# The opening of a fused retention and ternary FFN kernel: tanh ahead of W1's square sums, W_fc's absolute sum ahead of W2's square sum

## The chip, the cores and the metric

The kernel runs on the 8 cores of one Trainium2 chip. Each core takes 2 of the 16 sequences (2048 tokens) and computes all of the layers for them; the weights are read by every core. There is no traffic between the cores. The metric is the device time of the slowest core in microseconds, as a median over runs.

## What is computed

Cut to what matters (H = 256, F = 1024; `x` is 16 x 1024 x 256):

```python
x0  = layernorm(x)                                   # no weights
sig = sigmoid(x0 @ W_ret + b_ret)
ret = scan(xi = 0.5 * s_t + 0.5 * xi)                # along the sequence
h   = layernorm(x0 + ret) * ln1_scale + ln1_bias
ffn = gelu_tanh(h @ W1 + b1) @ W2 + b2
x   = x + layernorm(h + ffn) * ln2_scale + ln2_bias  # first layer

q(W) = sign(W) * min(round(|W| / mean|W|), 1)        # ternary weights
g   = gelu(layernorm(x) @ q(W_fc).T)
x   = x + (layernorm(g) * ln_w + ln_b) @ q(W_proj).T # second layer
```

## The kernel before

A core's tokens are worked in 4 blocks of 512 (4 tiles of 128). The first layer of block k and the second layer of an earlier block share a step (`step(k)`, k = 0 to 3); `second_layers` ends with the second layers that are left. Matrix products are made in float16 from high and low parts: `w1_hi` is W1 (times `ln1_scale`, scaled by a power of two) rounded to float16, `w1_lo` is the rest, and three products of parts stand for one. The powers of two come from sums of squares of the weights. So before the first block can start, the kernel makes these sums: ScalarE squares a weight and adds up along its rows, TensorE adds over the partitions by a product with ones, VectorE makes the scale. The ternary weights need the sum of the absolute values of W_fc and W_proj, made in the same way.

Each of the five engines has its own instruction stream, written out by hand as a function under `nc.Block()`, and runs it strictly in the order in which it is written. Semaphores (`wait_ge`, `then_inc`) order the engines among themselves. Nothing is scheduled by a planner: moving a line moves the instruction in that engine's queue, and an instruction that waits holds back all that stand behind it on its engine.

The opening is what stands ahead of the loop over `step(k)` in each stream:

- SyncE (`sp`) issues the transfers on one queue: x of block 0 in two halves, W_ret, the first half of W1, x of block 1, the second half of W1, W2, W_fc, the broadcast rows, W_proj. W_fc's issue waits until the first half of W1 has landed.
- GpSimd (`pool`) makes the reciprocal roots of the layer norms (`inverse_root`: variance plus eps, a power of -0.5, the negated mean), normalises the tiles that VectorE doesn't, and makes parts of `w1_lo`.
- ScalarE (`act`): the square sum of W_ret, `wret_hi`, the copies of block 0's transposed `x0` (`x0T_hi`), the square sums of W1's two halves, the tanh of block 0's gates, the square sum of W2, `x0T_hi` of block 1, W1's high parts, the absolute sum of W_fc, the copies of the transposed `xhat` (`xhT_hi`), the absolute sums of W_proj, W2's high parts.
- VectorE (`dve`): statistics of the layer norms, scales, low parts, the scan of block 0, `hs` (the scan's result transposed back, plus `x0`), `hidden_scales` (the scales of the hidden layer) with `b1_full` as its last instruction, which signals `b1_ready`. `b1_ready` releases the first gelu on ScalarE, a part of `w1_lo` on GpSimd and `down_first` on TensorE.
- TensorE (`pe`): warming products on constant data (`keep_warm`), the transposes of `x0`, the gates of block 0, the transposes back of the scan (`retention_back`), the transposes of block 1 (into the ring banks; `x0_of[1]` is the tile `z`), the products of W1 with the layer norm's bias (`bias_products`), the gates of block 1, the sums over the partitions, the transposes of `xhat`. Then `up_first(0, 0)`, the first product with W1.

In the steps, ScalarE makes for each half of W_fc and W_proj a Sign and then a Relu (`below`), which VectorE uses for the ternary weights (`ternary`).

## Time and profile before

| | us |
|---|---|
| median of 3 runs | 206.79 |
| lowest and highest run | 205.62, 208.84 |
| the profiled execution | 208.19 |
| span of its slowest core (core 1), first to last instruction | 206.5 |
| spans of its eight cores | 201.2 to 206.5 |
| TensorE busy (core 1) | 192.2 (93%) |
| GpSimd busy | 168.3 (82%) |
| VectorE busy | 159.8 (77%) |
| ScalarE busy | 146.3 (71%) |

The profiled execution's own time is 1.7 us longer than its span and 1.4 us longer than the median of the runs. Durations are from this one execution. Times within it count from the first instruction of each core. Lines such as L626 are lines of the kernel before. TensorE's transposes are matmuls with the identity; a float32 product appears as two records, so one pair of `bias_products` is 8 records.

### The profile page before, as it was taken

What the parts mean: (1) busy time and instruction counts of PE and PEld (TensorE: products, weight loads), DVE (VectorE), ACT (ScalarE), POOL (GpSimd) and SP (SyncE); (2) the same over time, 40 slices, a digit from 0 to 9 for tenths busy, and PEclk for the clock granted to TensorE, in tenths of its full rate; (3) what the DMA queues carried; (4) which work ended last, traced back from release to release, by engine and by line L of the source; (5) the groups of instructions that cost most, each with busy time, mean ns of one, the idle gap of its engine ahead of it and who ended that gap; (6) DMA issues with size and microseconds to landing.
All of it is one profiled execution on the core that took longest, in us unless ns stands there. A gap on an engine that the chain in (4) does not pass through costs nothing.

```text
span 206.5 us, 3637 instructions; the slowest of 8 cores (201.2 to 206.5 us)
## 1 busy us (share of the span) xinstructions
PE 192.2 (93%) x1301; PEld 130.5 (63%) x1301; DVE 159.8 (77%) x375; ACT 146.3 (71%) x229; POOL 168.3 (82%) x204
## 2 busy tenths in 40 slices
PE   7594999999999999999999999999999999999980
PEld 2243775667745768667865688566866685666670
DVE  0828687999799999799399474956199759987993
ACT  2246579999499856999486472855599998797910
POOL 3616297999896499998999999899979996989872
PEclk9998899999999999999999999999999999999997
DMA  4689900030000300000000000030000000300113
GB/s 135 130 247 356 308 25 0 2 105 2 0 3 0 102 0 3 2 0 0 3 0 0 3 0 0 0 105 0 2 5 2 0 0 3 102 0 0 54 36 116
DMA packets 7569, 9.54 MB, mean 46 GB/s; under 512 B 512, under 2 KB 6912, under 8 KB 7552
## 3 DMA queue, kind: packets, MB, share of 16 engines
q1 hardware_dynamic: 7408, 9.31, 14.6%
q8 instruction: 10, 0.16, 0.3%
q10 hardware_dynamic: 144, 0.02, 0.1%
q14 instruction: 7, 0.06, 0.1%
HBM read 7.22 MB, written 2.10 MB: 45 GB/s over the span
## 4 chain that ended last, share of the span: by engine, by line
PE 42%; POOL 12%; DVE 11%; issue 3%; DVEq 0%; POOLq 0%
PE ring L1227 17%; PE acc L1227 17%; POOL work L459 4%; PE front L1209 2%; PE front L1334 2%; POOL x L387 2%; DVE g2T_lo L1041 2%; POOL h_res L473 2%; DVE bn L929 1%; PE front L1227 1%; POOL h_res L471 1%; DVE work L1027 1%; DVE ret L962 1%; DVE y L1016 1%; POOL xhat L387 1%
## 5 line engine op out<-in xcount | busy, mean ns | idle before, releaser
L688 ACT ACTIVATE ring<-ring,b_full,w_scale 128x512 f32<-128x512 f32 x32 | 23.9, 748 | 19.7 <-PE ring L1227 19.7
L459 POOL TENSOR_TENSOR work<-work,square 128x512 f32<-128x512 f32 x26 | 32.9, 1268 | 2.9
L1227 PE MATMUL acc<-w_hi,g1T_hi 128*128 128x256 f16 x128 | 34.9, 273 | 0.0
L1227 PE MATMUL acc<-w_lo,g1T_hi 128*128 128x256 f16 x128 | 34.9, 273 | 0.0
L1227 PE MATMUL acc<-w_hi,g1T_lo 128*128 128x256 f16 x128 | 34.9, 273 | 0.0
L1123 DVE SCALAR_TENSOR_TENSOR g1T_lo<-ring,part_inv,g1T_hi 128x512 f16<-128x512 f32 x32 | 23.5, 737 | 9.7 <-ACT g1T_hi L692 9.7
L1041 DVE SCALAR_TENSOR_TENSOR g2T_lo<-ring,gate_col,g2T_hi 128x512 f16<-128x512 f32 x32 | 23.8, 745 | 4.6 <-ACT square L677 3.1
L1227 PE MATMUL ring<-xhT_hi,w_lo 128*128 128x512 f16 x64 | 24.2, 379 | 0.0
L1227 PE MATMUL ring<-xhT_hi,w_hi 128*128 128x512 f16 x64 | 24.2, 379 | 0.0
L655 ACT ACTIVATE ring<-ring 128x512 f32<-128x512 f32 x32 | 19.1, 596 | 5.5 <-PE ring L1227 5.5
L722 ACT ACTIVATE g2T_hi<-ring,gate_col 128x512 f16<-128x512 f32 x32 | 22.0, 687 | 1.1
L692 ACT ACTIVATE g1T_hi<-ring,part_inv 128x512 f16<-128x512 f32 x32 | 22.0, 688 | 1.0
L1227 PE MATMUL acc<-qproj,g2T_hi 128*128 128x256 f16 x96 | 22.1, 272 | 0.0
L1227 PE MATMUL acc<-qproj,g2T_lo 128*128 128x256 f16 x96 | 22.1, 273 | 0.0
L1027 DVE TENSOR_TENSOR work<-ring,work 128x512 f32<-128x512 f32 x28 | 19.1, 682 | 0.1
L1227 PE MATMUL ring<-xhT_lo,w_hi 128*128 128x512 f16 x64 | 19.0, 379 | 0.0
L1227 PE MATMUL ring<-w_raw,qfc 128*128 128x512 f16 x64 | 16.0, 379 | 0.0
L677 ACT ACTIVATE square<-ring 128x512 f32<-128x512 f32 x27 | 15.9, 590 | 0.0
L1227 PEld LDWEIGHTS acc<-w_hi,g1T_hi 128*128 128x128 f16 x128 | 12.5, 98 | 4.2 <-issue 0.5
L1227 PEld LDWEIGHTS acc<-w_lo,g1T_hi 128*128 128x128 f16 x128 | 12.5, 98 | 3.7
L1202 PE MATMUL acc<-warm 128*128 128x512 f16 x37 | 12.6, 484 | 1.4 <-POOL warm L356 1.4
L1227 PEld LDWEIGHTS acc<-w_hi,g1T_lo 128*128 128x128 f16 x128 | 12.5, 98 | 1.5
(234 smaller groups left out, 484.5 us busy)
## 6 DMA issues: line engine op xcount, KB each, us to landing
x_in<-x_dram SPq DMA_DIRECT2D x3, 512.0 KB, 5.0
out_dram<-y SPq DMA_DIRECT2D x6, 256.0 KB, 2.2
w_raw<-L_attn_W_dram SPq DMA_DIRECT2D x2, 512.0 KB, 7.8
x<-L_attn_W_dram SPq DMA_DIRECT2D x1, 1024.0 KB, 12.8
wfc_raw<-L_ffn_W_fc_dram SPq DMA_DIRECT2D x1, 1024.0 KB, 11.7
wproj_raw<-L_ffn_W_proj_dram SPq DMA_DIRECT2D x2, 512.0 KB, 9.4
rows<-rows_dram SPq DMA_DIRECT2D x1, 640.0 KB, 7.9
x_in<-x_dram SPq DMA_DIRECT2D x2, 256.0 KB, 4.2
```

Source lines behind the costliest of these rows:

```text
L387: last = pool.tensor_scalar(dst[:, t], src[:, t], neg_mean[n][:, t:t + 1], rstd[n][:, t:t + 1], ALU.add, ALU.mult)
L459: pool.tensor_tensor(total, total, square[:, square_home(b, c)], ALU.add).then_inc(sq_added, 1)
L655: act.activation(g[:], g[:], ACT.Gelu, scale=1.0 / NORM_SCALE).then_inc(gelu2, 1)
L677: act.activation(dst, ring[c % NG][:], ACT.Square).then_inc(squared, 1)
L688: act.activation(g[:], g[:], ACT.Gelu_apprx_tanh, bias=b1_full[:, c:c + 1], scale=w1_scale[:, 0:1]).then_inc(gelu1, 1)
L692: act.activation(g1T_hi[:, c], g[:], ACT.Copy, scale=part_inv[:, S_GELU:S_GELU + 1])\
L722: act.activation(g2T_hi[:, c], ring[c % NG][:], ACT.Copy, scale=gate_col[:, c:c + 1])\
L1027: dve.tensor_tensor(total, ring[c % NG][:], total, ALU.add).then_inc(g_added, 1)
L1041: dve.scalar_tensor_tensor(g2T_lo[:, c], ring[c % NG][:], gate_col[:, c:c + 1], g2T_hi[:, c], ALU.mult, ALU.subtract).then_inc(g2_lo, 1)
L1123: dve.scalar_tensor_tensor(g1T_lo[:, c], ring[c % NG][:], part_inv[:, S_GELU:S_GELU + 1], g1T_hi[:, c], ALU.mult, ALU.subtract).then_inc(g ...
L1202: pe.matmul(bank, warm[:, 0:P], warm[:], start=True, stop=True)
L1227: mm = pe.matmul(dst, lhsT, rhs, start=first and n == 0, stop=last and n == len(parts) - 1, **kw)
```

## The change

Only the opening and the ternary weights are touched.

- ScalarE: `gates_tanh(0)` moves ahead of the square sums of W1. Behind these stands now the absolute sum of W_fc, then `x0T_hi` of block 1 and W1's high parts, and W2's square sum behind them.
- SyncE: x of block 1 is issued ahead of both halves of W1.
- TensorE: the gates are taken in two pieces, `gates_by_high` (both products that need only `x0T_hi`) and `gates_by_low`. Those of block 1 stand, with pairs of bias products between them, ahead of the transposes of `xhat`; their low pieces stand behind. The sums over the partitions of W1 are now products with the squared `ln1_scale` (`w1_totals`) in place of three small instructions of VectorE. The sum of W2 and the last bias products come behind the low pieces. There are fewer warming products (29 in place of 37), and block 0's transposes go to the ring banks.
- VectorE and GpSimd: for block 0, the variance plus eps and the negated mean of two layer norms are made by VectorE (`root_inputs`), so that GpSimd only takes the power. W1's root and scales stand together, behind `hs`.
- Ternary weights: `signs` makes sign(w + t) in one pass, and VectorE takes the minimum of it and (w > t). The Relu passes and the negated threshold go.

```diff
 # sync
-            weight(w1_raw[:, 0:1], W1[0:P, :], "W1_0")
             load(1)
+            weight(w1_raw[:, 0:1], W1[0:P, :], "W1_0")
             weight(w1_raw[:, 1:2], W1[P:2 * P, :], "W1_1")
 # scalar
-            high_parts(0, x0T_hi, x0_transposed, x0_hi)
-            for kc in range(KC):
-                act.wait_ge(loaded[f"W1_{kc}"], 16)
-                act.activation(w1_junk[:, kc], w1_raw[:, kc], ACT.Square, accum_out=w1_sq[:, kc:kc + 1])\
-                    .then_inc(sums_w1, 1)
+            high_parts(0, x0T_hi, x0_transposed, x0_hi, ring_banks(0))
             act.wait_ge(ret_scaled, 2)
             gates_tanh(0)
+            for kc in range(KC):
+                w1_squares(kc)
+            abs_sums_fc()
+            high_parts(1, x0T_hi, x0_transposed, x0_hi, ring_banks(0))
+            act.wait_ge(w1_scaled, 1)
+            for kc in range(KC):
+                act.activation(w1_hi[:, kc], w1_raw[:, kc], ACT.Copy, scale=w1_inv[:, kc:kc + 1])\
+                    .then_inc(w1_hi_done, 1)
             act.wait_ge(loaded["W2"], 16)
             act.activation(w2_junk, w2_raw.rearrange("p c n -> p (c n)"), ACT.Square,
                            accum_out=sq_sum[:, S_W2:S_W2 + 1]).then_inc(sums_w2, 1)
-            high_parts(1, x0T_hi, x0_transposed, x0_hi, ring_banks(0))
-            act.wait_ge(w1_scaled, 2)
-            for kc in range(KC):
-                act.activation(w1_hi[:, kc], w1_raw[:, kc], ACT.Copy, scale=w1_inv[:, kc:kc + 1])\
-                    .then_inc(w1_hi_done, 1)
-            abs_sums_fc()
             high_parts(0, xhT_hi, xh_transposed, xh_hi, ring_banks(2))
...
-                act.activation(dst, flat, ACT.Sign, bias=nthr[:, n:n + 1], scale=-1.0).then_inc(signs_done, 1)
-                act.wait_ge(signs_done, 2 * n + half + 1)
-                act.activation(dst, dst, ACT.Relu).then_inc(below_done[n], 1)
+                act.activation(dst, flat, ACT.Sign, bias=thr[:, n:n + 1]).then_inc(signs_done[n], 1)
 # vector
+            root_inputs("x")
             small_columns()
+            normalise(0, x0, x_in[:, 0], "x", x0_first, X0_BY_VECTOR)
             retention_root()
-            normalise(0, x0, x_in[:, 0], "x", x0_first, X0_BY_VECTOR)
...
-            w1_squares()
             scan(0)
-            w1_root()
-            residual_in(0, w1_scales)
+            residual_in(0, w1_root_and_scales)
+            root_inputs("h")
             hidden_sums()
...
                 dve.scalar_tensor_tensor(flat_dst, flat, thr[:, n:n + 1], scratch[n][:, half * F:(half + 1) * F],
-                                         ALU.is_gt, ALU.subtract).then_inc(ternary_done, 1)
+                                         ALU.is_gt, ALU.min).then_inc(ternary_done, 1)
 # tensor
+            def gates_by_high(b, m):
+                cols_m = slice(m * P, (m + 1) * P)
...
+                for kc in range(KC):
+                    if m == 0:
+                        pe.wait_ge(x0_hi, nth(b, KC, kc + 1))
+                    products(front[m][:], ((wret_hi[:, kc, cols_m], x0T_hi[:, kc]),), first=kc == 0, last=False)
...
+                for kc in range(KC):
+                    products(front[m][:], ((wret_lo[:, kc, cols_m], x0T_hi[:, kc]),), first=False, last=False)
...
                     if k == 0 and c == ABS_TOTALS_AT:
+                        pe.wait_ge(w2_scaled, 1)
                         pe.wait_ge(sums_abs, 3)
...
             pe.wait_ge(x0_ready, 2)
             transposes(x0_of[1], x0_transposed, ring_banks(0))
-            for c in range(BIAS_FIRST, FC, 3):
-                keep_warm(WARM_RET)
-                bias_products(c, c + 3)
-            keep_warm(WARM_SUMS)
-            gates(1, (0,))
-            pe.wait_ge(sums_w2, 1)
-            over_partitions(w2_sums, sq_sum[:, S_W2:S_LNB + 1], totals_w2)
+            for m in range(KC):
+                bias_products(1 + 2 * m, 1 + 2 * (m + 1))
+                pe.wait_ge(hs_ready, m + 1)
+                gates_by_high(1, m)
+            bias_products(FC - 3, FC - 2)
+            keep_warm(WARM_XHAT)
             pe.wait_ge(xhat_first, 1)
             pe.wait_ge(xhat_ready, 1)
             transposes(xhat, xh_transposed, ring_banks(2))
-            keep_warm(WARM_XHAT)
-            gates(1, (1,))
+            for m in range(KC):
+                gates_by_low(1, m)
+            pe.wait_ge(sums_w2, 1)
+            over_partitions(w2_sums, sq_sum[:, S_W2:S_LNB + 1], totals_w2)
+            bias_products(FC - 2, FC)
```

How the instructions stand, at three places. A row is line, operation, what it writes and reads, size, and what it waits for.

ScalarE's queue in the opening, before, from the square sums of W1 (`y,w1_sq<-w1_raw`) to the copies of the transposed `xhat`; `front0` and `front1` are the gates, `x1` is where W2 lies.

```order
L753 ACTIVATE y,w1_sq<-w1_raw 128x1024 [waits loaded_W1_0]
L753 ACTIVATE y,w1_sq<-w1_raw 128x1024 [waits loaded_W1_1]
L621 ACTIVATE front0<-front0,bret_half,ret_scale 128x512 [waits gates_ready,ret_scaled]
L621 ACTIVATE front1<-front1,bret_half,ret_scale 128x512 [waits gates_ready]
L758 ACTIVATE g2T_hi,sq_sum<-x1 128x2048 [waits loaded_W2]
L616 ACTIVATE x0T_hi<-ring0 128x512 [waits x0_transposed]
L616 ACTIVATE x0T_hi<-ring1 128x512 [waits x0_transposed]
L763 ACTIVATE w1_hi<-w1_raw,w1_inv 128x1024 [waits w1_scaled]
L763 ACTIVATE w1_hi<-w1_raw,w1_inv 128x1024
L626 ACTIVATE work,abs_sum<-wfc_raw 128x2048 [waits loaded_W_fc]
L616 ACTIVATE xhT_hi<-ring2 128x512 [waits xh_transposed]
L616 ACTIVATE xhT_hi<-ring3 128x512 [waits xh_transposed]
```

The same stretch of ScalarE's queue in the change.

```order
L631 ACTIVATE front0<-front0,bret_half,ret_scale 128x512 [waits gates_ready,ret_scaled]
L631 ACTIVATE front1<-front1,bret_half,ret_scale 128x512 [waits gates_ready]
L657 ACTIVATE y,w1_sq<-w1_raw 128x1024 [waits loaded_W1_0]
L657 ACTIVATE y,w1_sq<-w1_raw 128x1024 [waits loaded_W1_1]
L636 ACTIVATE work,abs_sum<-wfc_raw 128x2048 [waits loaded_W_fc]
L626 ACTIVATE x0T_hi<-ring0 128x512 [waits x0_transposed]
L626 ACTIVATE x0T_hi<-ring1 128x512 [waits x0_transposed]
L772 ACTIVATE w1_hi<-w1_raw,w1_inv 128x1024 [waits w1_scaled]
L772 ACTIVATE w1_hi<-w1_raw,w1_inv 128x1024
L775 ACTIVATE g2T_hi,sq_sum<-x1 128x2048 [waits loaded_W2]
L626 ACTIVATE xhT_hi<-ring2 128x512 [waits xh_transposed]
L626 ACTIVATE xhT_hi<-ring3 128x512 [waits xh_transposed]
```

The tanh (`front`) moved up by two places. The absolute sum of W_fc moved from behind W1's high parts to ahead of block 1's `x0T_hi`, and W2's square sum from ahead of `x0T_hi` to behind W1's high parts.

SyncE's queue of transfers before, from W_ret on.

```order
L313 DMA wret_raw<-L0_attn_W_ret_dram 128x2x256
L313 DMA w1_raw<-L0_attn_W1_dram 128x1024 [waits x_first1]
L310 DMA x_in<-x_dram 128x4x256
L313 DMA w1_raw<-L0_attn_W1_dram 128x1024
L313 DMA x1<-L0_attn_W2_dram 128x8x256 [waits loaded_W_ret]
L313 DMA wfc_raw<-L0_ffn_W_fc_dram 128x2x1024 [waits loaded_W1_0]
L329 DMA rows<-rows_dram 128x1280 [waits loaded_W1_1]
```

And in the change.

```order
L316 DMA wret_raw<-L0_attn_W_ret_dram 128x2x256
L313 DMA x_in<-x_dram 128x4x256 [waits x_first1]
L316 DMA w1_raw<-L0_attn_W1_dram 128x1024 x2
L316 DMA x1<-L0_attn_W2_dram 128x8x256 [waits loaded_W_ret]
L316 DMA wfc_raw<-L0_ffn_W_fc_dram 128x2x1024 [waits loaded_W1_0]
L332 DMA rows<-rows_dram 128x1280 [waits loaded_W1_1]
L316 DMA wproj_raw<-L0_ffn_W_proj_dram 128x4x256 x2
```

x of block 1 (`x_in`) moved ahead of W1. What the issue of W_fc waits for stands one transfer further back.

TensorE before, between the last bias products and the transposes of `xhat`.

```order
L1220 MATMUL acc1<-cols,w1_raw 128x1 x6
L1202 MATMUL acc0<-warm 128x512 x3
L1227 MATMUL front0<-x0T_hi,wret_hi 128x512 [waits x0_lo]
L1227 MATMUL front0<-x0T_lo,wret_hi 128x512
L1227 MATMUL front0<-x0T_hi,wret_lo 128x512
L1227 MATMUL front0<-x0T_hi,wret_hi 128x512 [waits x0_lo]
L1227 MATMUL front0<-x0T_lo,wret_hi 128x512
L1227 MATMUL front0<-x0T_hi,wret_lo 128x512
L1214 MATMUL acc1<-sq_sum,ones 128x3 [waits sums_w2]
L1209 MATMUL ring2<-ident,xhat 128x128 [waits xhat_ready,xhat_first]
L1209 MATMUL ring2<-ident,xhat 128x128 x3
L1209 MATMUL ring3<-ident,xhat 128x128 x4
```

TensorE in the change, from the first pair of bias products behind the transposes of block 1 to those of `xhat`.

```order
L1255 MATMUL acc1<-cols,w1_raw 128x1 x4
L1262 MATMUL front0<-x0T_hi,wret_hi 128x512 [waits x0_hi,hs_ready]
L1262 MATMUL front0<-x0T_hi,wret_hi 128x512 [waits x0_hi]
L1262 MATMUL front0<-x0T_hi,wret_lo 128x512 x2
L1255 MATMUL acc1<-cols,w1_raw 128x1 x4
L1262 MATMUL front1<-x0T_hi,wret_hi 128x512 [waits hs_ready]
L1262 MATMUL front1<-x0T_hi,wret_hi 128x512
L1262 MATMUL front1<-x0T_hi,wret_lo 128x512 x2
L1255 MATMUL acc1<-cols,w1_raw 128x1 x2
L1217 MATMUL acc0<-warm 128x512
L1224 MATMUL ring2<-ident,xhat 128x128 [waits xhat_ready,xhat_first]
L1224 MATMUL ring2<-ident,xhat 128x128 x3
```

Before, one chunk of block 1's gates stood ahead of the transposes of `xhat` and waited for `x0T_lo`. Now the high pieces of both chunks stand there, wait for `x0T_hi`, and have pairs of bias products between them.

## Rows read from the trace of the kernel before

**Rows 1.** Cores: span and mean granted clock of TensorE, cores 0, 1, 5.

```profile
core 0: 201.2 us, clock 0.993
...
core 1: 206.5 us, clock 0.985
...
core 5: 205.6 us, clock 0.976
```

**Rows 2.** Timeline, VectorE, `b1_full` on cores 0, 1, 5: start, duration, engine, line, operation.

```profile
28.41 0.17 DVE L875 TENSOR_TENSOR b_full<-acc,cols 128x8 f32<-128x8 f32 x1
...
33.80 0.17 DVE L875 TENSOR_TENSOR b_full<-acc,cols 128x8 f32<-128x8 f32 x1
...
32.79 0.17 DVE L875 TENSOR_TENSOR b_full<-acc,cols 128x8 f32<-128x8 f32 x1
```

**Rows 3.** The page's 40 slices of core 1's span, busy tenths of TensorE.

```profile
PE   7594999999999999999999999999999999999980
```

**Rows 4.** Timeline, ScalarE, core 1; in brackets the idle time before, and its releaser.

```profile
16.59 1.06 ACT L753 ACTIVATE y<-w_raw 128x1024 f32<-128x1024 f32 x1 [3.21 <-DMA w_raw<-L_attn_W_dram]
...
17.64 1.40 ACT L621 ACTIVATE front<-front,bret_half,ret_scale 128x512 f32<-128x512 f32 x2
...
26.90 1.91 ACT L626 ACTIVATE work<-wfc_raw 128x2048 f32<-128x2048 f32 x1
...
30.24 1.09 ACT L616 ACTIVATE xhT_hi<-ring 128x512 f16<-128x512 f32 x2 [1.35 <-PE ring L1209]
```

**Rows 5.** Timeline, ScalarE, core 5, from W2's square sum to the copies of `xhat`.

```profile
19.69 1.92 ACT L758 ACTIVATE g2T_hi<-x 128x2048 f32<-128x2048 f32 x1 [1.50 <-DMA x<-L_attn_W_dram]
...
21.60 1.07 ACT L616 ACTIVATE x0T_hi<-ring 128x512 f16<-128x512 f32 x2
22.56 2.19 ACT L763 ACTIVATE w_hi<-w_raw,w_inv 128x1024 f16<-128x1024 f32 x2
24.64 1.91 ACT L626 ACTIVATE work<-wfc_raw 128x2048 f32<-128x2048 f32 x1
...
29.35 1.09 ACT L616 ACTIVATE xhT_hi<-ring 128x512 f16<-128x512 f32 x2 [2.71 <-PE ring L1209]
```

**Rows 6.** Timeline, SyncE's issues: W_fc and the rows on core 1, W_fc on core 5.

```profile
10.98 0.37 SPq L313 DMA_DIRECT2D wfc_raw<-L_ffn_W_fc_dram  x1
16.58 0.34 SPq L329 DMA_DIRECT2D rows<-rows_dram  x1
...
11.71 0.37 SPq L313 DMA_DIRECT2D wfc_raw<-L_ffn_W_fc_dram  x1
```

**Rows 7.** Transfers: KB, us from issue to landing; core 1 twice, then core 5.

```profile
wfc_raw<-L_ffn_W_fc_dram SPq DMA_DIRECT2D x1, 1024.0 KB, 11.7
...
rows<-rows_dram SPq DMA_DIRECT2D x1, 640.0 KB, 7.9
...
wfc_raw<-L_ffn_W_fc_dram SPq DMA_DIRECT2D x1, 1024.0 KB, 12.0
```

**Rows 8.** TensorE, core 1: bias products and transposes (timeline), four products (chain of waits).

```profile
24.52 1.40 PE L1220 MATMUL acc<-cols,w_raw 128*128 128x1 f32 x12
...
58.95 1.09 PE L1209 MATMUL front<-ident,x 128*128 128x128 f32 x8 [0.47 <-POOL x L387]
...
86.47 0.86 PE ring L1227 x4
```

**Rows 9.** Stretches: length, busy us of PE, PEld, DVE, ACT, POOL, PEclk, DMA; cores 1, 1, 5.

```profile
16.00:19.40 3.40, 1.16 (x10) 1.16 (x11) 2.45 (x11) 2.46 (x4) 1.94 (x4) 0.97 1.02 349
19.40:22.70 3.30, 3.30 (x12) 1.74 (x13) 1.71 (x5) 2.00 (x2) 1.68 (x4) 0.52 0.94 312
...
24.90:28.30 3.40, 3.40 (x11) 1.17 (x11) 2.91 (x6) 1.74 (x2) 3.20 (x5) 0.50 0.81 277
```

More of the change, by code:

```diff
@@ L265, in stat1_at, with from_vector @@
             return {1: STAT1_FIRST_AT, LAST: STAT1_LATE_AT}.get(k, STAT1_AT)
+        def from_vector(n, b):
+            return b == 0 and n in ("x", "h")
         def store_tiles(b):
@@ L368, in inverse_root @@
             def inverse_root(n, b):
+                if from_vector(n, b):
+                    pool.wait_ge(eps_added[n], 1)
+                    pool.tensor_tensor(rstd[n][:], var_eps[n][:], expo[:], ALU.pow).then_inc(rs_done[n], 1)
+                    pool.wait_ge(negated[n], 1)
+                    pool.wait_ge(rs_done[n], 1)
+                    return
                 if n == "g":
@@ L633, in abs_sums_proj, with signs @@
                                ACT.Abs, accum_out=abs_sum[:, 1 + half:2 + half]).then_inc(sums_abs, 1)
-            def below(n, half):
+            def signs(n, half):
                 if (n, half) == (0, 0):
-                    act.wait_ge(nthr_ready, 1)
+                    act.wait_ge(abs_read, 1)
                 raw = (wfc_raw, wproj_raw)[n]
@@ L704, in step @@
                         gates_tanh(k + 1)
-                    if (k, c) in BELOW_AT:
-                        below(*BELOW_AT[k, c])
+                    if (k, c) in SIGNS_AT:
+                        signs(*SIGNS_AT[k, c])
                     if c == GATES_AT and gates_in(k):
@@ L1228, in products, with gates_by_low @@
                 return mm
+            def gates_by_high(b, m):
+                cols_m = slice(m * P, (m + 1) * P)
+                if (b, m) == (0, 0):
+                    pe.wait_ge(wret_hi_done, 1)
+                for kc in range(KC):
+                    if m == 0:
+                        pe.wait_ge(x0_hi, nth(b, KC, kc + 1))
+                    products(front[m][:], ((wret_hi[:, kc, cols_m], x0T_hi[:, kc]),), first=kc == 0, last=False)
+                if (b, m) == (0, 0):
+                    pe.wait_ge(wret_lo_done, 1)
+                for kc in range(KC):
+                    products(front[m][:], ((wret_lo[:, kc, cols_m], x0T_hi[:, kc]),), first=False, last=False)
+            def gates_by_low(b, m):
+                for kc in range(KC):
+                    if m == 0:
+                        pe.wait_ge(x0_lo, nth(b, KC, kc + 1))
+                    mm = products(front[m][:], ((wret_hi[:, kc, m * P:(m + 1) * P], x0T_lo[:, kc]),),
+                                  first=False, last=kc == KC - 1)
+                mm.then_inc(gates_ready, 1)
             def gates(b, chunks=range(KC)):
@@ L1240, in gates, with retention_back @@
                     mm.then_inc(gates_ready, 1)
-            def retention_back(b, between=0):
+            def retention_back(b, between=None):
                 for j in range(2):
@@ L1246, in retention_back @@
                         if j == 0:
-                            if m > 0:
-                                keep_warm(between)
+                            if m > 0 and between is not None:
+                                between()
                             pe.wait_ge(scan_ready, nth(b, KC, m + 1))
@@ L1507, in _ @@
             transposes(xhat, xh_transposed, ring_banks(2))
-            keep_warm(WARM_XHAT)
-            gates(1, (1,))
+            for m in range(KC):
+                gates_by_low(1, m)
+            pe.wait_ge(sums_w2, 1)
+            over_partitions(w2_sums, sq_sum[:, S_W2:S_LNB + 1], totals_w2)
+            bias_products(FC - 2, FC)
             for k in range(BLOCKS):
```

104 lines of the change are left out of this document (60 added, 44 removed).

## The prediction

> **What bounds the kernel now.** I read the spans of the eight cores first, then the timelines of each core's opening, then the transfers. The cores differ by 5 us although they run the same program [rows 1]. The instruction that writes `b1_full` (the last of the setup on VectorE, which signals `b1_ready`) starts at 28.41 on core 0, 33.80 on core 1 and 32.79 on core 5 [rows 2]. Subtracted from the three spans this leaves 172.8, 172.7 and 172.8 us. So everything behind `b1_ready` takes the same time on every core, and a core's time is decided by when it gets there. The kernel's time is that of the core that gets there last, here core 1. The slices of the page say why: TensorE is busy to nine tenths or more in every slice from the fifth to the last but two, and below that only in the opening [rows 3]. Behind the opening the change does little, so the question is how far it moves the latest `b1_full`.
>
> Walk back from there. `b1_full` starts 3.56 us (core 1) and 3.44 us (core 5) after ScalarE begins to copy the transposed `xhat` out of PSUM (`xhT_hi`: 30.24 and 29.35) [rows 2, 4, 5]. On core 1 what comes ahead of that hangs on W1: ScalarE sat 3.2 us for the second half of W1, began its square sum at 16.59, and only behind it, at 17.64, took the tanh of the gates, which the scan, `hs`, the statistics and `xhat` all need [rows 4]. W_fc is not waited for: it was issued at 10.98 and took 11.7 us, so it landed at 22.7, and ScalarE read it at 26.90 [rows 4, 6, 7].
>
> **The change, on ScalarE.** The tanh now stands ahead of the square sums of W1, so the wait for W1 no longer holds the gates. That takes away the wait of core 1. But the second edit puts another in its place. The absolute sum of W_fc now stands ahead of the copies of the second block (`x0T_hi`), of W1's high parts, and of W2's square sum, and all of them stand ahead of `xhT_hi` in one in-order queue. From the landing of W_fc, `xhT_hi` therefore needs at least: the absolute sum, 1.91; the two copies, 0.96; the high parts, 2.08; W2's square sum, 1.91. These are the steps from start to start on core 5 (19.69 to 21.60, to 22.56, to 24.64; the two sums have the same 128x2048 form and I give both 1.91) [rows 5]. With 0.04 to get going they make 6.9 us.
>
> **When W_fc lands.** On core 1 at 10.98 + 11.7 = 22.7, on core 5 at 11.71 + 12.0 = 23.7 [rows 6, 7]. Its issue waits for the first half of W1, which the change puts behind x(1) in the queue, so it is issued later. I take the landing as unchanged: the bytes ahead of it are the same and W_fc only follows them. The row that speaks for it is that of the broadcast rows: issued as late as 16.58 they landed 7.9 us later, at 24.5, which is 1.8 us behind W_fc [rows 6, 7]. An issue at that time was early enough to keep the stream going. The bounds: no later at all, or later by the whole delay of the issue. That is at most 16.59 - 10.98 = 5.6 us on core 1, since the first half of W1 still stands ahead of the second, whose landing starts the row at 16.59 [rows 4, 6].
>
> So `xhT_hi` starts at 23.7 + 6.9 = 30.6 on core 5 (29.35 before) and at 29.6 on core 1 (30.24 before). Core 1 gains 0.6, core 5 loses 1.25 and becomes the last. Its `b1_full` is at 30.6 + 3.44 = 34.05, the span 34.05 + 172.8 = 206.85: 0.35 us more than before.
>
> **What TensorE adds.** Until `x0T_hi` is there TensorE has nothing to do. On core 5 of before the transposes of the second block were done when ScalarE was free at 21.60 [rows 5]; in the change they are no later, and one pair of bias products follows (8 records of 1.40/12 us, 0.93 [rows 8]). From 22.5 at the latest until the first copy of `x0T_hi` (23.71 + 1.91 + 0.55 = 26.2) TensorE stands still, 3.7 us or more. Core 1 of before shows what that leads to: TensorE was busy for 1.16 of the 3.40 us from 16.0, and in the 3.3 us after them the granted clock was 0.52, that is 1.2 instead of 2.4 GHz; core 5 had such a stretch of 3.4 us at 0.50 [rows 9]. Behind the second copy (26.75) the way to `xhT_hi` on TensorE is: three gate products (0.65, three quarters of 0.86), 8 records of bias (0.93), four gate products (0.86), 4 records of bias (0.47), one warming product (0.22, a quarter of 0.86) and four transposes (0.55, half of 1.09): 3.7 us at full clock [rows 8]. That ends at 30.4, just hidden by ScalarE's 30.6. With the first 3.3 us after the standstill at half clock, from 26.2 to 29.5, it loses half of the 2.75 us that fall into this way, 1.4 us, of which 0.2 are hidden: +1.2. If all of it ran at half clock it would end at 34.1: +3.5. I take 1.2, since both stretches in the rows ended after 3.3 and 3.4 us, and keep 0 and 3.5 as bounds.
>
> The Trainium skill (TensorE: Matmul & The Clock Gate, "HAM oscillation — how this bites in real kernels") describes bursts of matmuls that wait for a transfer in between and begin again at the low clock each time. Core 1's stretch agrees. By that rule the second burst here starts at 1.2 GHz, which is what the sum above charges from the rows; without it the sum would be 206.85.
>
> **The other edits**, each taken at nothing. The statistics' small steps move from GpSimd to VectorE, x(1) is fetched first, and W1's sums over the partitions go to TensorE by two kinds of products: all of this ends well ahead of 26 us, and the wait for W_fc hides it. It would count only if that wait were gone. At most it could be worth what the fastest core shows, below. The wait for `w2_scaled` ahead of the absolute totals comes two `up_first` (2.6 us) after the start of the step, later than `w2_scaled`, which is 0.2 us ahead of `b1_full`: nothing waits. The four Relu passes that go, and one VectorE instruction, lie in steps 0 and 1, where TensorE waits for GpSimd and not for ScalarE (0.47 us at 58.95 [rows 8]). GpSimd's chain from `b1_ready` is untouched, so I take 0, with that 0.47 as the most it could give.
>
> **Sum.** 206.5 + 0.35 + 1.2 = 208.0 us of span, +1.5. The profiled execution took 208.19 for its span of 206.5 and would become 209.7. The median of the runs is 206.79, 1.4 below that execution, and with +1.5 it becomes 208.3. By the bounds of the clock it is 207.1 to 210.6.
>
> **Rivals.** A, the opening gets faster. If W_fc lands early enough not to be waited for, every core opens as the one with the earliest data does: core 0's `b1_full` at 28.41 against 33.80, 5.4 us less, 201.1 us of span and 201.4 in the median. It decides itself at the landing on the last core: at 23.3 us the change breaks even if the clock stays up, at 19.2 it is 2% faster. For it: the execution shown is slower than the median, and the transfers differ by several us between cores. Against it: when W_fc is late, W1 is late too, and before gained just as much from early data.
>
> B, W_fc lands later by the delay of its issue. With 5.6 us on core 1 the landing is at 28.3, `xhT_hi` at 35.2, `b1_full` at 38.8, the span 211.5: +5.0, 211.8 in the median. For it: fewer bytes stand in the queue when it is issued. Against it: the broadcast rows.
>
> C, TensorE's clock stays up: only the wait moves, 207.1. For it: before's cores 1 and 5 had their slow stretches at different places of the program, so it isn't fixed where one falls. Against it: the standstill is longer than any that the rows show.
>
> That the change does not do what it says is no rival: the order of the instructions shows the tanh ahead and W_fc's sum in its new place.
>
> **How the numbers follow.** The forecast (a wait for W_fc and a slow stretch, 207.5 to 210) gets 0.55, C 0.15, A 0.17, B 0.13. The predicted time is the forecast's, 208.3. About 2% is what a measurement of this kernel can tell from no change, so faster begins below 202.65 and slower above 210.9. A reaches past 202.65 only with nearly its whole price: 0.08. B passes 210.9 in more than half of its cases and the forecast hardly ever: 0.10. The rest, 0.82, is within 2%. The range of 205.0 to 210.4 leaves out most of A (about 0.1) and the worse part of B and of the slow clock (about 0.1).
>
> **What would show it.** ScalarE idle until W_fc lands, directly ahead of its absolute sum, on the slowest core, and from there `x0T_hi`, the high parts, W2's sum and `xhT_hi` without a gap or with one for TensorE. TensorE still for 4 us or more in the twenties, and a granted clock of 0.5 behind it. The span minus the start of `b1_full` again 172.8. The tanh right behind the gates on every core. It is wrong if ScalarE finds W_fc there when it gets to it, if the landing has moved by more than 1 us, or if the stretch behind `b1_full` has changed by more than half a us.

## The result, and the profile after

The changed kernel takes 212.62 us (median; 212.3 to 213.28), the kernel before in the same comparison 207.81 us. The ratio is 1.025, with a 95% interval of 1.019 to 1.031: slower, though the interval leaves open whether by more than 2%. Ratios here and below are taken over undisturbed executions of both kernels, so they are not always the quotient of the medians. The forecast was 208.3 with a range of 205.0 to 210.4, so the result lies outside the range, on the high side. It also lies above the 210.9 from which the prediction counted the change as slower; that case was given 0.10 and was put down to a late landing of W_fc, which is not what happened.

The profiled execution took 212.3 us for a span of 210.5 us; the sum of the forecast gave 209.7 for a span of 208.0. Spans and mean granted clocks of the fastest and the slowest core, to be held against [rows 1]:

```profile
core 0: 205.1 us, clock 0.978
...
core 5: 210.5 us, clock 0.956
```

Every core of the changed kernel is above 205 us; before, two were near 201. The start of the instruction that writes `b1_full` (`b_full` in the rows) on cores 0 and 5, which answers to [rows 2]; the last row is the wait for the absolute sums that follows it:

```profile
32.07 0.17 DVE L885 TENSOR_TENSOR b_full<-acc,cols 128x8 f32<-128x8 f32 x1
...
37.11 0.17 DVE L885 TENSOR_TENSOR b_full<-acc,cols 128x8 f32<-128x8 f32 x1
39.51 0.16 DVE L890 TENSOR_SCALAR thr<-acc 128x2 f32<-128x2 f32 x1 [2.23 <-PE acc L1440]
```

205.1 - 32.07 = 173.0 and 210.5 - 37.11 = 173.4, where it was 172.8 before; the other cores lie between 173.0 and 173.5. So 0.2 to 0.7 us a core are lost behind `b1_full`, and the rest of the loss is made ahead of it. ScalarE of core 5 from the squares of W1 on, against [rows 5] (`y<-w_raw`: squares of W1; `g2T_hi<-x`: W2's square sum; `work<-wfc_raw`: W_fc's absolute sum):

```profile
13.39 0.75 ACT L631 ACTIVATE front<-front,bret_half,ret_scale 128x512 f32<-128x512 f32 x1 [0.48 <-PE front L1262]
14.07 1.05 ACT L657 ACTIVATE y<-w_raw 128x1024 f32<-128x1024 f32 x1
...
23.34 1.91 ACT L636 ACTIVATE work<-wfc_raw 128x2048 f32<-128x2048 f32 x1 [6.93 <-DMA wfc_raw<-L_ffn_W_fc_dram]
...
25.24 1.06 ACT L626 ACTIVATE x0T_hi<-ring 128x512 f16<-128x512 f32 x2
26.20 2.18 ACT L772 ACTIVATE w_hi<-w_raw,w_inv 128x1024 f16<-128x1024 f32 x2
28.28 1.90 ACT L775 ACTIVATE g2T_hi<-x 128x2048 f32<-128x2048 f32 x1
...
33.04 0.60 ACT L626 ACTIVATE xhT_hi<-ring 128x512 f16<-128x512 f32 x1 [2.77 <-PE ring L1224]
```

The tanh is right behind the gates now and no wait for W1 stands ahead of it. But ScalarE stands 6.93 us for W_fc; all eight cores do this, for 2.32 us or more. W2's sum ends at 30.27 and `xhT_hi` comes 2.77 us later, because TensorE has not transposed `xhat` yet; this second wait is 2.76 or 2.77 us on every core. W_fc's issue and transfer on core 5, against [rows 6, 7]:

```profile
13.93 0.38 SPq L316 DMA_DIRECT2D wfc_raw<-L_ffn_W_fc_dram  x1
```

```profile
wfc_raw<-L_ffn_W_fc_dram SPq DMA_DIRECT2D x1, 1024.0 KB, 9.4
```

It was issued 2.2 us later than before and took 2.6 us less. It landed at 23.3, where 23.7 was forecast. TensorE of core 5 meanwhile:

```profile
19.45 0.95 PE L1255 MATMUL acc<-cols,w_raw 128*128 128x1 f32 x8
25.96 1.01 PE L1262 MATMUL front<-x0T_hi,wret_hi 128*128 128x512 f16 x2 [5.57 <-ACT x0T_hi L626]
26.77 1.06 PE L1262 MATMUL front<-x0T_hi,wret_lo 128*128 128x512 f16 x2
27.62 1.71 PE L1255 MATMUL acc<-cols,w_raw 128*128 128x1 f32 x8
29.19 1.01 PE L1262 MATMUL front<-x0T_hi,wret_hi 128*128 128x512 f16 x2
...
30.85 0.85 PE L1255 MATMUL acc<-cols,w_raw 128*128 128x1 f32 x4
31.56 0.59 PE L1217 MATMUL acc<-warm 128*128 128x512 f16 x1
31.94 1.92 PE L1224 MATMUL ring<-ident,xhat 128*128 128x128 f32 x8
```

It stands 5.57 us and then works without a gap, but eight bias records take 1.71 instead of 0.95 us and the transposes 1.92 instead of 1.09 [rows 8]. Stretches of core 5 (length, busy us of PE, PEld, DVE, ACT, POOL, granted clock, DMA share, GB/s), against [rows 9]:

```profile
20.00:24.00 4.00, 0.40 (x4) 0.31 (x3) 1.44 (x11) 0.67 (x1) 2.79 (x4) 0.65 0.94 241
24.00:28.00 4.00, 2.04 (x7) 1.10 (x7) 2.15 (x5) 4.00 (x6) 0.00 (x0) 0.50 0.48 163
28.00:32.00 4.00, 4.00 (x17) 2.89 (x17) 1.31 (x3) 2.27 (x3) 3.46 (x4) 0.50 0.00 0
32.00:36.00 4.00, 4.00 (x22) 3.11 (x20) 1.87 (x6) 2.70 (x5) 0.00 (x0) 0.64 0.00 0
36.00:40.00 4.00, 4.00 (x25) 2.31 (x25) 1.54 (x9) 3.48 (x6) 2.64 (x4) 1.00 0.00 0
```

The clock fell at about 21.2, 0.8 us after TensorE had stopped, and is back only between 32 and 36. With two levels, 0.5 and 1.0, a mean of 0.64 means that 2.9 of these 4 us were at the low one, so it came back at about 34.9, 8.9 us after TensorE had resumed. On the eight cores, read in the same way, this took 7.1 to 9.3 us. The two rows of the page, TensorE's busy tenths and its granted clock in 40 slices of core 5's span, against [rows 3]:

```profile
PE   7778099999999999899999999999999999999980
...
PEclk9999556999999999999999999999999999999995
```

### The profile page after: what moved, and what is told of

Its sections match the earlier page's. It is cut to its first block, busy times and chain, and to the rows that moved or that the text cites. A ratio compares the mean times of both kernels' runs of the same rounds, so it can differ in the third digit from the quotient of the medians.

```text
span 210.5 us, 3623 instructions; the slowest of 8 cores (205.1 to 210.5 us)
## 1 busy us (share of the span) xinstructions
PE 192.8 (92%) x1299; PEld 132.0 (63%) x1299; DVE 158.7 (75%) x374; ACT 142.5 (68%) x225; POOL 166.6 (79%) x200
## 4 chain that ended last, share of the span: by engine, by line
PE 41%; POOL 12%; DVE 11%; issue 3%; DVEq 0%; POOLq 0%
PE ring L1262 17%; PE acc L1262 17%; POOL work L468 4%; PE front L1224 2%; PE front L1392 2%; POOL x L396 2%; DVE g2T_lo L1056 2%; POOL h_res L482 2%; DVE bn L937 1%; PE front L1262 1%; POOL h_res L480 1%; DVE work L1042 1%; DVE ret L977 1%; DVE y L1031 1%; POOL xhat L396 1%
## 5 line engine op out<-in xcount | busy, mean ns | idle before, releaser
L1262 PE MATMUL acc<-w_lo,g1T_hi 128*128 128x256 f16 x128 | 34.9, 273 | 0.0
L1262 PE MATMUL acc<-w_hi,g1T_hi 128*128 128x256 f16 x128 | 34.9, 273 | 0.0
L1262 PE MATMUL acc<-w_hi,g1T_lo 128*128 128x256 f16 x128 | 34.9, 273 | 0.0
L1138 DVE SCALAR_TENSOR_TENSOR g1T_lo<-ring,part_inv,g1T_hi 128x512 f16<-128x512 f32 x32 | 23.3, 736 | 9.6 <-ACT g1T_hi L705 9.6
L412 POOL TENSOR_TENSOR w_lo<-y,w_hi 128x256 f16<-128x256 f32 x6 | 4.6, 793 | 10.9 <-DVE b_full L885 5.7
```

What stands on the lines that cost most here:

```text
L412: pool.tensor_tensor(w1_lo[:, kc, cut], w1_product[:, kc, cut], w1_hi[:, kc, cut], ALU.subtract)\
L1138: dve.scalar_tensor_tensor(g1T_lo[:, c], ring[c % NG][:], part_inv[:, S_GELU:S_GELU + 1], g1T_hi[:, c], ALU.mult, ALU.subtract).then_inc(g ...
L1262: mm = pe.matmul(dst, lhsT, rhs, start=first and n == 0, stop=last and n == len(parts) - 1, **kw)
```

## The experiments

The theory after this reading: ScalarE's new order makes it wait for W_fc; TensorE, which needs `x0T_hi`, stands still meanwhile; and its clock then stays low for most of the way to `b1_full`. The rivals: TensorE's own new order is what costs (R1); the order of the transfers is (R2); the clock stays low for its time whatever TensorE does, so that only the standstill counts (R3). "Before" is always that of the same comparison.

**The clock alone.** Wide filler products (`keep_warm`, 512 columns on constant data) on TensorE while it would stand:

```diff
                 bias_products(1 + 2 * m, 1 + 2 * (m + 1))
+                if m == 0:
+                    keep_warm(25)
```

> The changed kernel with 25 warming products between the first pair of bias products and the gates of block 1, where TensorE stands still for 5.6 us on the slowest core; nothing else is changed, so ScalarE waits for W_fc as before. Theory (the wait for W_fc, made worse by a TensorE that resumes at half clock): the granted clock stays at 1.0 through the twenties, ScalarE's idle time of 2.8 us ahead of xhT_hi goes, b1_full comes 3.4 us after xhT_hi in place of 4.1, and the stretch behind b1_full is 172.8 again in place of 173.4: about 4 us less than the change, 208.6. Rival 1 (the wait alone is the loss, the clock costs nothing): no difference, 212.6. Rival 2 (the new order of TensorE's own work is the loss): no difference either, or slower by the 5.4 us of warming products.

Measured: 208.32 us, ratio to before 1.002 (0.997 to 1.007). The changed kernel alone stood at 1.025, so the low clock carries about 4 of the 4.8 us by which it is slower than before. Core 0, the slowest here, still waits for W_fc; ScalarE and stretches:

```profile
23.27 1.91 ACT L636 ACTIVATE work<-wfc_raw 128x2048 f32<-128x2048 f32 x1 [5.66 <-DMA wfc_raw<-L_ffn_W_fc_dram]
...
30.10 1.07 ACT L626 ACTIVATE xhT_hi<-ring 128x512 f16<-128x512 f32 x2
```

```profile
20.00:24.00 4.00, 4.00 (x24) 2.10 (x24) 1.72 (x12) 0.73 (x1) 3.07 (x4) 1.00 0.99 310
24.00:28.00 4.00, 4.00 (x24) 2.19 (x23) 2.21 (x6) 4.00 (x6) 0.00 (x0) 1.00 0.75 253
28.00:32.00 4.00, 4.00 (x32) 3.27 (x31) 2.52 (x7) 4.00 (x6) 3.47 (x4) 1.00 0.01 5
```

W_fc is read at nearly the same time as on core 5 above, but `xhT_hi` follows after 6.83 us and not 9.70, and the clock is 1.00 through the openings of all eight cores.

**The two sums put back.** W2's square sum ahead of `x0T_hi`, W_fc's absolute sum behind W1's high parts, as before; everything else as changed:

```diff
-            abs_sums_fc()
+            act.wait_ge(loaded["W2"], 16)
+            act.activation(w2_junk, w2_raw.rearrange("p c n -> p (c n)"), ACT.Square,
+                           accum_out=sq_sum[:, S_W2:S_W2 + 1]).then_inc(sums_w2, 1)
             high_parts(1, x0T_hi, x0_transposed, x0_hi, ring_banks(0))
...
-            act.wait_ge(loaded["W2"], 16)
-            act.activation(w2_junk, w2_raw.rearrange("p c n -> p (c n)"), ACT.Square,
-                           accum_out=sq_sum[:, S_W2:S_W2 + 1]).then_inc(sums_w2, 1)
+            abs_sums_fc()
```

> The changed kernel with only the two sums put back where they stood before: W2's square sum ahead of block 1's x0T_hi, W_fc's absolute sum behind W1's high parts. Theory: nothing waits for W_fc any more, ScalarE waits for W2 instead, which lands some 3 us earlier; x0T_hi near 21.6 on a slow core in place of 25.2, TensorE stands still for under 2 us, xhT_hi near 27: span about 204 to 205, median about 206, 6 us less than the change and 1 to 2 less than before. Rival 2 (TensorE's new order): stays above 210. Rival 3 (x(1) ahead of W1 in the queue): stays above 210.

Measured: 208.79 us, ratio 1.005 (1.000 to 1.011). The loss is gone, but the gain that was expected is not there. W2's sum holds `x0T_hi` as well, and TensorE stands, up to 2.56 us on core 4, and loses the clock:

```profile
22.27 1.01 PE L1262 MATMUL front<-x0T_hi,wret_hi 128*128 128x512 f16 x2 [2.56 <-ACT x0T_hi L626]
```

Seven cores lost it, for 3 to 10 us. Core 7 did not stand for `x0T_hi` and kept it, and its span is 200.1 us against 207.0 of core 4.

**Both sums last.** `x0T_hi` and W1's high parts straight behind W1's squares, then W2's sum, then W_fc's:

```diff
-            abs_sums_fc()
             high_parts(1, x0T_hi, x0_transposed, x0_hi, ring_banks(0))
...
             act.wait_ge(loaded["W2"], 16)
             act.activation(w2_junk, w2_raw.rearrange("p c n -> p (c n)"), ACT.Square,
                            accum_out=sq_sum[:, S_W2:S_W2 + 1]).then_inc(sums_w2, 1)
+            abs_sums_fc()
```

> The changed kernel with both sums behind: x0T_hi and W1's high parts directly behind W1's square sums, then W2's square sum, then W_fc's absolute sum. Theory: no weight but W1 is waited for ahead of x0T_hi, TensorE never stands still for long, and W_fc has landed when it is read; xhT_hi near 25.5 to 26.5 on the slow cores, b1_full near 29.5, span about 202 to 203, median about 204: better than before and than the run with the sums put back. Rival 2 or 3: stays above 210.

Measured: 204.62 us, ratio 0.988 (0.978 to 0.997): faster than before, with TensorE's order and the order of the transfers exactly as in the changed kernel. So R1 and R2 are not what costs. The profiled execution took 209.15 us, the other three 203.97 to 204.88. In it seven cores kept the clock and have spans of 201.8 to 202.8 us; core 5 stood 1.62 us for W1's second half, lost the clock and took 207.4.

This run also tells the price of the place of one sum. It differs from the changed kernel in the place of W_fc's sum alone and takes 8.0 us less (204.62 against 212.62). With the fillers, which kept the clock, 4.3 of these came back; the other 3.7 go with the wait for W_fc that is still there. Against before, the rest of the change, with W2's sum in its late place, is then worth 1.2%. Which part of it gains this was not tested one by one.

**W_fc earlier.** In SP's queue W_fc ahead of W2, ScalarE's order as in the changed kernel:

```diff
             sp.wait_ge(loaded["W_ret"], 16)
-            weight(w2_raw, W2, "W2")
+            weight(wfc_raw[:], W_fcT, "W_fc")
             sp.wait_ge(loaded["W1_0"], 16)
-            weight(wfc_raw[:], W_fcT, "W_fc")
+            weight(w2_raw, W2, "W2")
```

> The changed kernel with W_fc ahead of W2 in the queue of transfers; ScalarE's order stays. Theory: W_fc lands where W2 did, about 3 us earlier (near 20 on a slow core), so the whole chain from the absolute sum on comes 3 us earlier, and TensorE stands still for 2 to 3 us less: 3 to 5 us less than the change, 207.5 to 209.5. If only the order of the work and not the landing counted, no difference: 212.6.

Measured: 207.25 us, ratio 1.004 (0.998 to 1.010). The cost follows the wait: core 5 finds W_fc there at 16.46, keeps the clock and has a span of 200.3; core 4 gets it at 19.84, TensorE stands 2.75 us, and the span is 207.4. The other six waited up to 2.13 us for it and have spans of 200.9 to 205.4. Core 2 lost the clock at about 19.4, although TensorE had not stood for more than 0.35 us at a time in the 9 us before, and has 203.0.

**x(1) and W1 in their old places in the queue.**

```diff
-            load(1)
             weight(w1_raw[:, 0:1], W1[0:P, :], "W1_0")
+            load(1)
```

> The changed kernel with one edit: in SP's queue W1's first half stands again ahead of x of block 1, as before. The forecast set this edit at nothing. Theory (what loses is the wait for W_fc and the half clock behind it; the queue's order among these two plays no part, since W_fc is issued behind both): ScalarE still stands for W_fc until 20 to 24 us, TensorE still stands 3 to 6 us for x0T_hi of block 1, b1_full of the latest core 35.5 to 38, time 211.5 to 213.5 us, ratio 1.01 to 1.03. Rival (x of block 1 ahead of W1 makes W1 late, and the order put back wins 1 us or more): 209.5 to 211.

Measured: 212.94 us, ratio 1.024 (1.018 to 1.030), as the changed kernel. The edit is worth nothing, as forecast, and R2 falls.

**The swap of the sums alone, in the kernel before.** Compared twice; the first time gave 212.78 us against 209.4 and no interval.

```diff
-            act.wait_ge(loaded["W2"], 16)
-            act.activation(w2_junk, w2_raw.rearrange("p c n -> p (c n)"), ACT.Square,
-                           accum_out=sq_sum[:, S_W2:S_W2 + 1]).then_inc(sums_w2, 1)
+            abs_sums_fc()
             high_parts(1, x0T_hi, x0_transposed, x0_hi, ring_banks(0))
...
-            abs_sums_fc()
+            act.wait_ge(loaded["W2"], 16)
+            act.activation(w2_junk, w2_raw.rearrange("p c n -> p (c n)"), ACT.Square,
+                           accum_out=sq_sum[:, S_W2:S_W2 + 1]).then_inc(sums_w2, 1)
```

> The kernel before with one edit: ScalarE takes W_fc's absolute sum ahead of x0T_hi of block 1 and W2's square sum behind W1's high parts; TensorE's order, tanh, queue and all else as before. Theory (the swap makes ScalarE wait for W_fc, whatever the rest of the change does): ScalarE stands for W_fc until it lands at 22 to 25 us, x0T_hi of block 1 follows at about 25 to 27, W2's sum ends at about 30 to 32, and because TensorE here takes the W2 totals ahead of xhat's transposes, these wait for it: xhT_hi about 31.5 to 33, b1_full about 35 to 36.5 on the latest cores against 33.8 before, time 208.5 to 211 us, ratio 1.007 to 1.02. Rival (TensorE's new order is what loses, and the swap only shows because of it): no slower than before, ratio within 0.995 to 1.005.

> The kernel before with only the two sums swapped on ScalarE, as in e6_before_swap, where ScalarE stood for W_fc on all eight cores and the latest b1_full was 36.48, but the comparison gave no interval. Theory: the swap alone costs 1 to 3 us in the old order of TensorE: time 1.005 to 1.015 of that of before. Rival: no difference, 0.995 to 1.005.

Measured the second time: 211.52 us, ratio 1.019 (1.013 to 1.025). That is more than the 1.005 to 1.015 expected, and most of the whole loss, without any other part of the change. It is also what the swap is worth in the changed kernel (1.025 against 1.005 with the sums put back), so within the intervals TensorE's new order does not make it dearer. ScalarE of core 2, the slowest:

```profile
23.38 1.91 ACT L626 ACTIVATE work<-wfc_raw 128x2048 f32<-128x2048 f32 x1 [6.99 <-DMA wfc_raw<-L_ffn_W_fc_dram]
```

**Tanh ahead of W1's squares alone, in the kernel before.**

```diff
+            act.wait_ge(ret_scaled, 2)
+            gates_tanh(0)
             for kc in range(KC):
                 act.wait_ge(loaded[f"W1_{kc}"], 16)
...
-            act.wait_ge(ret_scaled, 2)
-            gates_tanh(0)
```

> The kernel before with one edit: block 0's tanh stands ahead of the two W1 square sums on ScalarE. Forecast's step (c) said that tanh ahead of the squares takes the wait for W1 away. Theory A (it does so alone): tanh comes at about 13 us instead of 17.6 on cores 1 and 5, the retention of block 0 up to 3 us earlier, b1_full of the latest core 31 to 32.5 instead of 33.8, time 204.5 to 206, ratio 0.985 to 0.995. Theory B (TensorE in its old order still stands for the W1 sums ahead of the retention's transposes, so tanh alone gives nothing; it needs the new order on TensorE as well): b1_full 33 to 34, time 207 to 209.5, ratio 0.995 to 1.005. I expect B.

Measured: 213.18 us, ratio 1.019 (1.013 to 1.026). Neither expectation holds: the part that was meant to take a wait away makes the old kernel slower. TensorE there takes W1's totals ahead of everything that follows, and W1's squares now come behind the tanh. TensorE stands 3.4 to 3.7 us for them on all eight cores, and all lose the clock, at the latest 2.0 us after it goes on; core 7:

```profile
21.24 0.40 PE L1214 MATMUL ring<-sq_sum,ones 128*128 128x4 f32 x2 [3.67 <-DVE sq_sum L843]
21.50 1.85 PE L1220 MATMUL acc<-cols,w_raw 128*128 128x1 f32 x8
```

In the changed kernel W1's totals stand behind the retention's transposes, so this wait does not arise there. What the tanh gains in that order was not tested by itself.

**Wide products behind the standstill, not in it.**

```diff
                 gates_by_high(1, m)
+                if m == 0:
+                    keep_warm(10)
```

> The changed kernel with ten wide filler products on TensorE right behind the first four high-part gate products of block 1, so behind the standstill and not in it. It tells why the half clock lasted until 34 to 36 us. Theory A (the clock stays low because what follows the standstill is thin on TensorE: products of one column and transposes; wide products bring it back): granted clock back at 1.00 at about 29 to 31 us on the cores that stood still, xhat's transposes at full speed (about 1.1 us instead of 1.92), b1_full 36 to 38 on the latest core, time 211 to 213.5. Theory B (it stays low for its time whatever TensorE does): the ten products take 4.3 us at half clock, the clock comes back at 34 to 36 as before, the transposes start at about 36, b1_full 39.5 to 41, time 214.5 to 216.5.

Measured: 213.25 us, ratio 1.020 (1.014 to 1.025). Core 2, the slowest; TensorE resumed at 26.20 after standing 5.86 us:

```profile
26.00:28.00 2.00, 1.80 (x5) 0.68 (x6) 1.92 (x5) 2.00 (x4) 0.00 (x0) 0.50 0.45 154
28.00:30.00 2.00, 2.00 (x7) 0.60 (x6) 1.54 (x4) 2.00 (x2) 1.58 (x2) 0.50 0.00 0
30.00:32.00 2.00, 2.00 (x8) 0.86 (x6) 0.00 (x0) 0.50 (x2) 1.89 (x3) 0.58 0.00 0
32.00:34.00 2.00, 2.00 (x18) 1.62 (x17) 0.00 (x0) 0.00 (x0) 0.00 (x0) 1.00 0.00 0
```

By these means the clock was back at 31.7, 5.5 us after resuming, and on the eight cores after 3.5 to 5.5 us, against 7.1 to 9.3 us in the changed kernel. R3 falls: how long the clock stays low depends on what TensorE does behind the standstill. The time is no better, since the ten products stand in the way to `xhT_hi` themselves; on core 2 they took 4.22 us.

**A better order.** The run with both sums last, and the first bias product (which waits for W1's second half) behind the retention's transposes, with filler in its place:

```diff
-            retention_back(0, first_bias_products)
+            retention_back(0, lambda: keep_warm(WARM_BACK + 2))
+            keep_warm(2)
+            first_bias_products()
```

> The changed kernel with W2's square sum and W_fc's absolute sum (in this order) last, behind x0T_hi of block 1 and W1's high parts, as in the run e3_sums_last, and with the first bias product (which waits for W1's second half) moved from between the retention's transposes to behind them, four wide filler products standing in its place and two ahead of it. In e3_sums_last seven cores kept the clock at 1.00 with spans of 201.8 to 202.8, and one lost it at 18 us because TensorE stood 1.62 us for W1's second half. Theory (idle TensorE costs the clock, the clock costs 5 us): with more filler ahead of that wait all cores stay at 1.00, b1_full 29 to 30.5, spans 202 to 203.5, time 203.5 to 205, ratio to before 0.978 to 0.99. Rival (the filler delays the retention's transposes and what follows by as much as it saves): spans 203.5 to 205, ratio 0.99 to 1.0.

Measured: 206.18 us, ratio 0.987 (0.982 to 0.991), spans, clock and ratio as expected, the time 1.2 us above what was expected. The clock is at 1.00 in the openings of all cores, and the eight spans lie within 0.8 us, fastest and slowest:

```profile
core 3: 202.7 us, clock 0.993
core 4: 203.5 us, clock 0.988
```

Then W_fc's sum behind `xhT_hi` too, once with this filler and once without:

```diff
-            abs_sums_fc()
             high_parts(0, xhT_hi, xh_transposed, xh_hi, ring_banks(2))
+            abs_sums_fc()
```

> e8_sums_last_w1_late with W_fc's absolute sum behind the copies of xhat (xhT_hi); the filler products stay. Theory: ScalarE has 0.9 us less ahead of xhT_hi (TensorE's transposes of xhat, done at 26.5 on core 4 of that run, become the limit), b1_full 29 to 30, spans 202 to 203, clock 1.00 on all cores, time 204.5 to 205.5, ratio 0.98 to 0.987. Rival (W_fc's sum was hidden anyway): same as e8_sums_last_w1_late, 205.5 to 206.5.

> The changed kernel with W2's square sum behind W1's high parts and W_fc's absolute sum behind even the copies of xhat (xhT_hi), and with the first bias product, which waits for W1's second half, behind the retention's transposes and not between them; no filler product is added. Theory: in e8_sums_last_w1_late W_fc's sum (1.91 us) still stood ahead of xhT_hi, and six added filler products (1.3 us) ahead of W1's totals; without both xhT_hi starts 1 to 2.5 us earlier, b1_full at 28 to 29.5 where the clock stays up, spans 200.5 to 202.5, time 202.5 to 204.5, ratio to before 0.97 to 0.985. Rival (with so little filler a core or two loses the clock again, as core 5 of e3_sums_last did, and the latest core sets the time): a core with a span of 205 to 207, time 205 to 208, ratio 0.985 to 1.0.

Measured with filler: 205.64 us, ratio 0.986 (0.980 to 0.993), so hardly more than without the move, and between what was expected and its rival. `b1_full` does come 0.9 us earlier (29.30 against 30.21 on core 0), but the span of core 0 is 202.9 us both times: behind `b1_full` it now takes 173.6 and not 172.7 us. ScalarE is still at the sums that were put off, so its first gelu (`ring<-ring,b_full`) comes 2.36 us after `b1_full` where it came 1.00 us after; without the move first, then with it:

```profile
31.21 0.73 ACT L701 ACTIVATE ring<-ring,b_full,w_scale 128x512 f32<-128x512 f32 x1
...
31.66 0.74 ACT L701 ACTIVATE ring<-ring,b_full,w_scale 128x512 f32<-128x512 f32 x1
```

TensorE waits for these sums too, but only 0.31 us:

```profile
30.87 0.35 PE L1438 MATMUL acc<-abs_sum,ones 128*128 128x1 f32 x2 [0.31 <-ACT work L641]
```

Without filler: 204.96 us, ratio 0.983 (0.976 to 0.989), the lowest ratio here; the ratio is as expected, the time 0.5 us above. In the profiled execution, which took 211.95 us where the other five took 204.69 to 205.58, two of its cores lost the clock and had spans of 209.3 and 210.1, as the rival had it. Between the last four orders (ratios 0.988, 0.987, 0.986, 0.983) the intervals do not decide.

## Why the prediction was wrong, point by point

**What bounds the kernel**: held. The latest core's `b1_full` and a nearly constant rest set the time, though the rest on core 5 was 173.4 and not 172.8: just more than the half us that the prediction named as a sign of being wrong.

**ScalarE's new wait, and where W_fc lands**: held. The landing was 23.3 against 23.7; on the eight cores the issue came 1.7 to 3.3 us later than in the execution of before, and the landing between 0.9 us earlier and 1.0 us later. And from the start of W_fc's sum to the end of W2's took 6.93 us against 6.9. That the wait for W1 no longer stands ahead of the tanh held; moved by itself in the kernel before, the tanh costs.

**The slow stretch on TensorE**: this is the step that failed, in its words "With the first 3.3 us after the standstill at half clock". The standstill was seen, and the way from it to `xhT_hi` was counted rightly; the clock stayed low for 8.9 us after TensorE resumed and not for 3.3. On core 5 this made ScalarE wait 2.77 us where 1.2 was charged, and drew out what comes behind: from `xhT_hi` to `b1_full` took 4.07 us and not 3.44, since the later transposes and most of the low-part gate products still ran at half clock. The term left out of the sum altogether is that tail.

The span then adds up: -0.4 for the landing, +1.6 for ScalarE's wait, +0.6 for the tail, +0.6 behind `b1_full`, in all 2.4 of the 2.5 us by which 210.5 exceeds 208.0. Where the +0.6 behind comes from stays open. With the fillers it is gone on core 0 (206.2 - 33.59 = 172.6), but other cores of that run have up to 173.0 with the clock at 1.00 all through the opening.

Why 3.3 us did not carry over: the two stretches of before that stood for it (3.3 us on core 1, 3.4 on core 5) show what TensorE did in them. On core 5, ahead of the fall and in the stretch, stood this:

```profile
23.66 1.39 PE L1220 MATMUL acc<-cols,w_raw 128*128 128x1 f32 x12
24.92 1.44 PE L1202 MATMUL acc<-warm 128*128 128x512 f16 x3
26.16 0.63 PE L1227 MATMUL front<-x0T_hi,wret_hi 128*128 128x512 f16 x1
```

From 24.92 to 28.5 came only products of 512 columns: three warming ones and six for the gates. On core 1 six warming products were spread over its slow stretch. Of the seven fillers between block 1's transposes and `xhat`'s the change left one. Behind the standstill now come eight gate products of 512 columns with one-column bias products between them, and then 128-column transposes. The prediction took a duration from the trace without asking what TensorE was doing meanwhile; the run with ten wide products behind the standstill shows that the duration hangs on this. What it is about the products that counts, the runs do not separate. The bound of +3.5, "if all of it ran at half clock", gives a span of 210.35, near the 210.5 measured, but partly by luck: it has ScalarE's wait too long (3.5 for 2.77) and lacks both the tail and the +0.6 behind.

The Trainium skill (TensorE: Matmul & The Clock Gate, "HAM oscillation — how this bites in real kernels") describes that each burst behind a wait begins at the low clock. Here the trace agrees on seven cores, which began again at 0.50. Core 0, which had stood 1.88 us, went on at 1.00 and fell 0.3 us later (resumed at 21.51; the clock of 0.73 from 20 to 24 puts the fall at 21.8). Core 1 of before, which the prediction names beside the page, was like that too: by its 0.97 from 16.00 to 19.40 [rows 9] the clock fell at 19.2, behind a standstill that had ended at 18.24.

**From the span to the median**: missed as well. The forecast carried over that the profiled execution of before lay 1.4 us above its median; that of the changed kernel lies 0.3 below (212.3 against 212.62). That makes the other 1.7 of the 4.3 us by which the median exceeds the forecast. The four executions of before spread from 205.6 to 209.8 us, those of the changed kernel over 1.0 us, so that one execution of before lay 1.4 us above its median was nothing to carry over. Why the spread shrank was not tested.

**The other edits at nothing**: held for the queue (1.024 with the old order against 1.025). The wait for `w2_scaled` was not seen to hold TensorE. The ternary edit and the moves between VectorE and GpSimd were not tested by themselves. The rivals: C's mechanism, made real by the fillers, gave a ratio of 1.002, which on the 206.79 of before is 207.2 for the 207.1 worked out. A did not happen, as no core found W_fc there. B did not: the landing was 0.4 us earlier on core 5 and at most 1.0 us later on any core.

## What to carry to other kernels

In the queue of an in-order engine, put the work that waits for the last transfer behind the work that others wait for: moving one sum, with nothing removed, turned a ratio of 1.025 into 0.988. When a wait stops TensorE, do not carry a duration of the half clock from one place of a program to another: the 3.3 us read where 512-column products ran became 7.1 to 9.3 us here, and 3.5 to 5.5 with ten such products put behind the standstill. Look at what runs behind the wait, and at what fillers a change removes around it. An edit that takes a wait away can make a kernel slower where another engine's order still hangs on what it moved back, as the tanh alone did.

## What the runs showed of the hardware

A busy TensorE can stay at the low clock far longer than had been expected. Core 6 of the last version without filler, in the execution of 211.95 us, stood for only 1.66 us and resumed at 16.45. Apart from 0.24 us at 17.3 it did not stand again, and from 18 at the latest until about 34.8 it was at 1.2 GHz (the stretches left out here read 0.50 too), so for 16.8 us or more:

```profile
18.00:22.00 4.00, 4.00 (x20) 3.63 (x19) 1.38 (x2) 0.00 (x0) 1.29 (x3) 0.50 0.94 261
...
30.00:34.00 4.00, 4.00 (x17) 2.99 (x16) 0.98 (x2) 1.52 (x3) 1.00 (x2) 0.50 0.00 0
34.00:38.00 4.00, 4.00 (x23) 2.59 (x22) 1.94 (x11) 4.00 (x7) 1.08 (x2) 0.90 0.00 0
```

And a fall needs no long standstill. Core 5 of before had TensorE busy throughout ahead of its stretch; the clock of 0.73 puts the fall at about 24.9:

```profile
22.00:24.00 2.00, 2.00 (x19) 1.85 (x18) 1.93 (x10) 2.00 (x4) 1.70 (x2) 1.00 1.03 184
24.00:26.00 2.00, 2.00 (x13) 1.32 (x13) 1.83 (x8) 2.00 (x2) 1.74 (x4) 0.73 0.80 280
```

Cores with the sums put back lost the clock around standstills of 0.42 to 2.56 us. W_fc's transfer was issued 2.2 us later on core 5 and landed 0.4 us earlier; the most that a core's landing moved was 1.0 us later. These are two executions of two kernels, so it shows only that the later issue did not show in the landing as a whole.
